# One RWKV time-mix layer on TensorE and VectorE: stacked fp32r mixing products, a slot table, and first projections run beside the scan

## The chip, the cores and the metric

One NeuronCore of a Trainium2 chip runs the whole kernel. The metric is the device time of one execution in microseconds. TensorE does the matrix products (PE in the rows, PEld its weight loads), VectorE (DVE), ScalarE (ACT) and GpSimd (POOL) the elementwise work, and SyncE (SP) issues the transfers.

## The reference, cut to what matters

Three cross-attention layers come first and are not touched. The last layer is an RWKV block over x of 4 batches, 512 steps and 512 features:

```python
xa  = ln1(x);  sx = shift(xa) - xa
xxx = tanh((xa + sx * maa_x) @ maa_w1).reshape(b, l, 5, 32)
xxx = einsum('blfd,fde->blfe', xxx, maa_w2)          # "mixing products"
xk, xw, xv, xr, xg = xa + sx * (maa_stack + xxx)     # one for each of five names
w = exp(-exp(time_decay + tanh(xw @ td_w1) @ td_w2))
r, k, v, g = xr @ Wr.T, xk @ Wk.T, xv @ Wv.T, silu(xg @ Wg.T)
for t: a = k_t v_t^T;  out_t = r_t (u * a + s);  s = a + w_t * s   # 32 heads of 16 x 16
x1 = x + groupnorm(out) * g @ Wo.T
xc = ln2(x1);  sx2 = shift(xc) - xc
out = x1 + sigmoid((xc + sx2 * ffn_r) @ Wfr.T) * (relu((xc + sx2 * ffn_k) @ Wfk.T)**2 @ Wfv.T)
```

## The kernel before

`time_mix` keeps features on the 128 partitions, in four feature tiles (`ft`) of 512 steps. For each batch b there is one *scan* of 64 *slots*: slot i treats feature tile i // 16 and value column j = i % 16. In a slot TensorE spreads a row of v into a PSUM tile `wide` (`spread_pair`, two slots at a time, four slots ahead, from the split v_hi and v_lo), VectorE multiplies it by k (`outer`, L2213) and runs the recurrence over the 512 steps (L2229), GpSimd multiplies the state by r (L2104), and TensorE sums four such results into `got` (`gather_quad`, L1826). After the fourth slot of the next feature tile, VectorE adds the bonus (`finish`, L2207).

All other work of the layer runs *beside* a scan, on the engines' own in-order queues. Each engine's program is a set of generators that yield slot numbers; `Beside.take(i)` runs everything due by slot i. Beside scan b run: the gate g of b (`gates`), group norm, output product and feed-forward of b-1 (`rest`), and the norm, the mixing and k, w, v, r of b+1 (`projections`). For b = 0 the projections run before the first scan, in a stretch called the *prologue* here; after the last scan `rest(3)` runs alone (the *tail*).

Every side product on TensorE takes one of two PSUM banks in turn (`use`): product n waits until product n-2 has been read out, by ScalarE or VectorE (`TAKER`). A *quarter* is one output tile of a 512 x 512 projection: four fp32 matmuls of 128x512 in one bank (L1694, L1702). Each fp32 matmul shows as two records.

The twenty mixing products of a batch (five names f by four feature tiles) are fp32 matmuls with a contraction of 32 (L1710, L1712). VectorE then adds the `maa` column and multiplies by sx (L2157), GpSimd adds xa (L2059), and the result lies in `mixed[f % 2]`. They are issued four in a row, at slots 22, 24, 43, 53 and 60. The four quarters of r are all issued at slot 61, ahead of the last gather of the scan.

Big weights of 1 MB each (`w_big`, two buffers) are loaded by SP in the order of use. All constants are waited for together (`s_const`) before any engine of the layer starts.

Of the kernel before, what the change touches and what calls it, by code (L numbers as in the profile page):

```python
# [11 lines left out]
P = 128  # L12
B = 4
# [1536 lines left out]
def time_mix(nc, dram, spill, out):  # L1550
# [8 lines left out]

    NAMES = ("k", "w", "v", "r", "g")  # L1560
# [4 lines left out]
    WIDE = 5  # L1565
    with ExitStack() as ctx:
# [3 lines left out]
        def sem(what):  # L1570
# [14 lines left out]
        w_maa2 = sb("w_maa2", [P, D])  # L1585
        w_two = sb("w_two", [96, D])
# [7 lines left out]
        xn = {k: sb(f"xn_{k}", [P, QT, D]) for k in ("a", "c")}  # L1594
        xa = {k: sb(f"xa_{k}", [P, FT, T + 1]) for k in ("a", "c")}
        sx = xn
        mixed = [sb(f"mixed{i}", [P, FT, T]) for i in range(2)]
        lora = sb("lora", [P, T])
        lora_two = sb("lora_two", [96, T])
# [5 lines left out]
        spread_raw = y_j[0].rearrange("p (j m) -> p j m", m=P)  # L1605
# [17 lines left out]
        s_bn, s_mv, s_var, s_rstd, s_shift, s_xn, s_first, s_sx = (  # L1623
            sem(n) for n in ("bn_stats", "bn_aggr", "variance", "rstd", "shift_ready", "xn_ready", "first_column", "difference"))

        s_zs, s_z, s_mix, s_dec = sem("z_scaled"), sem("z_ready"), sem("mix_ready"), sem("decay_ready")

# [4 lines left out]
        weights = [(name, 0) for name in ("k", "v", "r")]  # L1632
# [20 lines left out]
        def of(what, b, i):  # L1653
            return bank[number[what, b, i] % 2]

        consts = ((ident[:, :], "ident"), (vec[:, :], "vec"), (before[:, :, :, :, :], "before"), (spread_raw, "spread"), (w_maa1[:, :, :], "maa1"), (w_maa2[:, :], "maa2"),
                  (w_two[:, :], "two"), (w_td1[:, :, :], "td1"), (gather[:, :, :], "gather"), (heads[:, :], "heads"), (heads_out[:, :], "heads_out"),
                  (heads_in[:, :], "heads_in"), (heads_back[:, :], "heads_back"), (s0[:, :, :, :], "s0"))
        CONSTS = len(consts)
# [3 lines left out]
        def _(pe):  # L1663
# [11 lines left out]
            def weight(name, b):  # L1675
                n = W_AT[name, b]
                pe.wait_ge(s_w[n % 2], 16 * (n // 2 + 1))
                return w_big[n % 2]

            def turn(k, b):  # L1680

                pe.wait_ge(s_xn, QT * (LN[k, b] + 1))
                for ft in range(FT):
                    dst = use("turn_" + k, b, ft)
                    for qt in range(QT):
                        last = pe.transpose(dst[:, qt * P:qt * P + P], xn[k][:, qt, ft * P:ft * P + P], ident[:, :])  # L1686
                    last.then_inc(s_summed, 1)
# [17 lines left out]
            def projections(b):  # L1705
                def mix_in(f):
                    for ft in range(FT):
                        dst, at = use("maa2", b, FT * f + ft), slice(ft * P, ft * P + P)
                        if f < 4:
                            pe.matmul(dst[:, :], w_maa2[32 * f:32 * f + 32, at], lora[32 * f:32 * f + 32, :], start=True, stop=True).then_inc(s_summed, 1)  # L1710
                        else:
                            pe.matmul(dst[:, :], w_two[64:96, at], lora_two[64:96, :], start=True, stop=True).then_inc(s_summed, 1)  # L1712

                def ready(f):
                    pe.wait_ge(s_mix, FT * (5 * b + f + 1))

                yield 8
                turn("a", b)
                yield 18
                pe.wait_ge(s_z, FT * (b + 1))  # L1720
                for i, (lo, hi, row) in enumerate(((0, 128, 0), (128, 160, 64))):
                    dst = use("maa1", b, i)
                    for ft in range(FT):
                        last = pe.matmul(dst[row:row + hi - lo, :], w_maa1[:, ft, lo:hi], mixed[1][:, ft, :], start=(ft == 0), stop=(ft == FT - 1))
                    last.then_inc(s_summed, 1)
                yield 22
                pe.wait_ge(*took("maa1", b, 1))
                mix_in(0)
                yield 24
                mix_in(1)  # L1730
                for o, slot in enumerate((25, 26, 28, 29)):
                    yield slot
                    ready(0)
                    feature_major("k", b, o, mixed[0])
                yield 32
                ready(1)
                dst = use("td1", b, 0)
                for ft in range(FT):
                    last = pe.matmul(dst[0:64, :], w_td1[:, ft, :], mixed[1][:, ft, :], start=(ft == 0), stop=(ft == FT - 1))
                last.then_inc(s_summed, 1)  # L1740
                yield 33
                pe.wait_ge(*took("td1", b, 0))
                for o in range(FT):
                    dst = use("td2", b, o)
                    pe.matmul(dst[:, :], w_two[0:64, o * P:o * P + P], lora_two[0:64, :], start=True, stop=True).then_inc(s_summed, 1)
                yield 43
                mix_in(2)
                for o, slot in enumerate((48, 49, 50, 52)):
                    yield slot
                    ready(2)  # L1750
                    feature_major("v", b, o, mixed[0])
                yield 53
                mix_in(3)
                yield 60
                mix_in(4)
                for o in range(FT):
                    yield 61
                    ready(3)
                    feature_major("r", b, o, mixed[1])

            def gates(b):
                for o, slot in enumerate((1, 3, 10, 11)):
                    yield slot
                    pe.wait_ge(s_mix, FT * (5 * b + 5))
                    feature_major("g", b, o, mixed[0])

            def rest(b):
                t = act_t[b % 2]
                yield 0
                for ft in range(FT):  # L1770
                    pe.wait_ge(s_og, FT * b + ft + 1)
                    pe.matmul(use("mean", b, ft)[:, :], heads_out[:, :], t["v"][:, ft, :], start=True, stop=True).then_inc(s_summed, 1)  # L1772
                yield 4
# [5 lines left out]
                yield 9  # L1779
                pe.wait_ge(s_rs, 4 * (b + 1))  # L1780
                for ft in range(FT):
                    pe.matmul(use("back", b, ft)[:, :], heads_back[32 * ft:32 * ft + 32, :], t["w"][32 * ft:32 * ft + 32, 1, :], start=True, stop=True).then_inc(s_summed, 1)  # L1782
                for qt, slot in enumerate((16, 17, 20, 21)):
                    yield slot
                    pe.wait_ge(s_gated, FT * (b + 1))
                    time_major("o", b, qt, t["g"])
                yield 30
                turn("c", b)
                for o, slot in enumerate((36, 37, 40, 41)):
                    yield slot  # L1790
                    pe.wait_ge(s_km, FT * (b + 1))
                    feature_major("fk", b, o, mixed[0])
                for qt, slot in enumerate((42, 44, 45, 46)):
                    yield slot
                    pe.wait_ge(s_rm, FT * (b + 1))
                    time_major("fr", b, qt, mixed[1])
                for qt, slot in enumerate((54, 56, 57, 58)):
                    yield slot
# [31 lines left out]
            def bonuses(b):  # L1830
                for ft in range(FT):
                    yield N * ft + 7
# [4 lines left out]
            pe.wait_ge(s_const, CONSTS * 16)  # L1837
            pe.wait_ge(s_spread, 1)
            Beside(projections(0)).take(END)
            for b in range(B):  # L1840
                side = Beside(bonuses(b), gates(b), *([rest(b - 1)] if b else []), *([projections(b + 1)] if b + 1 < B else []))
# [13 lines left out]
        def _(sp):  # L1855
# [12 lines left out]
            sp.dma_start(xn["a"][:, :, :], spill["x"][0]).then_inc(s_xa_in, 16)  # L1868
            for dst, name in consts:
                sp.dma_start(dst, dram[name]).then_inc(s_const, 16)  # L1870
            for n, (name, b) in enumerate(weights):
                weight()
                if name == "g" and b + 1 < B:
                    sp.wait_ge(*took("maa2", b, 5 * FT - 1))
                    sp.dma_start(xn["a"][:, :, :], spill["x"][b + 1]).then_inc(s_xa_in, 16)
# [13 lines left out]
        def _(act):  # L1889
# [8 lines left out]
            def normed(k, b, src, qt):  # L1898
# [3 lines left out]
                act.activation(xn[k][:, qt, :], src[:, qt, :], ACT.Identity, bias=shift[n % 2][:, qt, :], scale=rstd[n % 2][:, qt, :]).then_inc(s_xn, 1)  # L1902

            def first_column(k, b):
                act.activation(xa[k][:, :, 0:1], before[:, b, 0 if k == "a" else 1, :, :], ACT.Copy).then_inc(s_first, 1)

            def projections(b):
                t = act_t[b % 2]
                for qt, slot in enumerate((6, 6, 7, 7)):
                    yield slot  # L1910
                    normed("a", b, xn["a"], qt)
                for ft, slot in enumerate((10, 10, 11, 11)):
                    yield slot
# [417 lines left out]
```

## Time and profile before

| what | value |
|---|---|
| median of three runs | 5123.62 us (5123.6 to 5130.14) |
| the profiled execution: its own time, its span | 5126.78 us, 5124.9 us |
| busy over the whole span: PE, DVE, ACT, POOL | 4483.5, 2983.8, 2353.8, 2006.7 us |
| granted TensorE clock, mean over the span | 0.913 of full speed |
| the layer's first transfer is issued at | 3962.89 us |

"Busy" counts the records of an engine; matmul records overlap. The granted clock is given as a share of 2.4 GHz, and 0.5 is its lower level of 1.2 GHz. In a timeline row the first number is the start, the second the length of the merged instructions, and the bracket the idle time before them with what ended it. Names lose their buffer numbers, and some are cut: `mix_w_maa` is `w_maa1` or `w_maa2`.

### The profile page before, as it was taken

How to read it: one execution, taken by the hardware profiler on the slowest of the kernel's cores; microseconds unless marked ns; L12 is line 12 of the kernel's file. 1: busy time of each engine (PE TensorE's matmuls, PEld its weight loads, DVE VectorE, ACT ScalarE, POOL GpSimd, SP SyncE). 2: the span in 40 equal slices, each digit the busy share in tenths (PEclk: the TensorE clock that was granted, in tenths of full speed). 3: DMA queues.
4: the chain of work that ended last, by engine and by line, in shares of the span. 5: the costliest groups of instructions: out<-in, count | busy, mean ns of one | idle time of the engine just before them, and what ended most of it. 6: DMA issues, size and time to landing. Idle time of an engine off the chain costs nothing. (4 is left out here: it accounts for less than half of the span.)

```text
span 5124.9 us, 74528 instructions
## 1 busy us (share of the span) xinstructions
PE 4483.5 (87%) x27968; PEld 2799.4 (55%) x27968; DVE 2983.8 (58%) x4439; ACT 2353.8 (46%) x3645; POOL 2006.7 (39%) x1783
## 2 busy tenths in 40 slices
PE   8997799969997799969996999999994788888887
PEld 7886444427785344437885777777773333333332
DVE  2113577734543677725443888888885176655672
ACT  2112377752223477742224888888881122222121
POOL 1112477754523577755334000000003265545462
PEclk9998799989998799989997999999997777888888
DMA  5442433312222333312223111111102100010101
GB/s 205 161 154 101 123 95 101 97 57 86 94 88 75 107 98 97 94 60 95 87 78 129 29 31 52 31 47 28 31 25 104 58 17 30 29 58 33 50 33 49
DMA packets 213149, 386.43 MB, mean 75 GB/s; under 512 B 34496, under 2 KB 78400, under 8 KB 205344
## 3 DMA queue, kind: packets, MB, share of 16 engines
q1 hardware_dynamic: 212768, 381.22, 23.4%
q8 instruction: 255, 4.18, 0.4%
q14 instruction: 126, 1.03, 0.1%
HBM read 278.33 MB, written 102.76 MB: 74 GB/s over the span
## 5 line engine op out<-in xcount | busy, mean ns | idle before, releaser
L730 DVE CUSTOM_DVE_ANT_0 at_unused<-at_score,at_mask 128x1024 f32<-128x1024 f32 x512 | 607.0, 1215 | 294.7 <-PE at_score L556 237.5
L711 ACT ACTIVATE at_probs_t<-at_flat,at_key_bias 128x512 f32<-128x512 f32 x1024 | 649.2, 685 | 265.4 <-PE at_flat L574 255.4
L642 POOL TENSOR_TENSOR at_pair<-at_probs_t 128x512 f32<-128x512 f32 x512 | 642.0, 1287 | 161.5 <-ACT at_probs_t L711 150.8
L1037 DVE CUSTOM_DVE_ANT_0 at_probs<-at_score,at_mask 128x1024 f32<-128x1024 f32 x512 | 617.5, 1220 | 108.5 <-PE at_score L888 82.4
L903 PE MATMUL at_half<-at_ident,at_probs 128*128 128x128 f32 x4096 | 568.9, 283 | 58.0 <-issue 44.0
L996 ACT ACTIVATE at_probs<-at_probs,at_low 128x1024 f32<-128x1024 f32 x512 | 594.3, 1161 | 0.2 <-DVE at_low L1037 0.2
L903 PEld LDWEIGHTS at_half<-at_ident,at_probs 128*128 128x128 f32 x4096 | 452.7, 144 | 186.2 <-DVE at_probs_t L1027 93.2
L574 PE MATMUL at_flat<-at_q_st,at_k_st 128*128 128x512 f32 x1024 | 422.4, 454 | 31.6 <-ACT at_probs_t L711 18.1
L2104 POOL TENSOR_TENSOR mix_y<-mix_r_t,mix_state 128x512 f32<-128x512 f32 x256 | 327.2, 1280 | 302.7 <-DVE mix_state L2229 241.1
L992 ACT COPY at_probs_t<-at_half 128x512 f32<-128x512 f32 x608 | 348.4, 590 | 164.8 <-PE at_half L903 157.1
L981 POOL COPY at_v<-at_v_all 128x128 f32<-128x128 f32 x32 | 9.4, 296 | 973.7 <-PE at_head_out L918 973.7
L574 PEld LDWEIGHTS at_flat<-at_q_st,at_k_st 128*128 128x128 f32 x1024 | 173.5, 188 | 380.2 <-ACT at_probs_t L711 224.8
L556 PE MATMUL at_score<-at_k_st,at_q_st 128*128 128x512 f32 x1024 | 316.9, 427 | 70.4 <-ACT at_ident_r L694 46.0
L1694 PE MATMUL mix_bank<-mix_mixed,mix_w_big 128*128 128x512 f32 x640 | 329.1, 669 | 25.5 <-DVE mix_r_t L2166 11.5
L1027 DVE COPY at_probs_t<-at_half 128x512 f32<-128x512 f32 x416 | 286.1, 688 | 88.7 <-PE at_half L903 87.1
L1295 ACT ACTIVATE ff_hid<-ff_half,ff_vec 128x512 f32<-128x512 f32 x128 | 88.3, 690 | 524.2 <-PE ff_half L40 524.2
L2229 DVE TENSOR_TENSOR_SCAN mix_state<-mix_w_t,mix_s,mix_wide 128x512 f32<-128x512 f32 x256 | 325.2, 1270 | 0.0
L556 PEld LDWEIGHTS at_score<-at_k_st,at_q_st 128*128 128x128 f32 x1024 | 197.7, 200 | 151.0 <-DMA at_key_u<-in_mask_t 46.8
L918 PE MATMUL at_head_out<-at_probs_t,at_v 128*32 128x128 f32 x8192 | 278.3, 277 | 0.0
L583 PE MATMUL at_head_out<-at_probs_t,at_v 128*32 128x512 f32 x2048 | 274.4, 608 | 0.0
L2213 DVE TENSOR_TENSOR mix_wide<-mix_wide,mix_k_t 128x512 f32<-128x512 f32 x256 | 174.7, 684 | 154.8 <-PE mix_wide L1814 154.7
L1694 PEld LDWEIGHTS mix_bank<-mix_mixed,mix_w_big 128*128 128x128 f32 x640 | 132.3, 215 | 216.9 <-issue 195.7
(250 smaller groups left out, 8499.1 us busy)
## 6 DMA issues: line engine op xcount, KB each, us to landing
at_k_st<-spill_k SPq DMA_DIRECT2D x384, 128.0 KB, 2.6
at_q_st<-spill_q SPq DMA_DIRECT2D x576, 64.0 KB, 2.3
ff_w_fc<-in_w_fc SPq DMA_DIRECT2D x128, 256.0 KB, 2.7
ff_w_pr<-in_w_pr SPq DMA_DIRECT2D x128, 256.0 KB, 3.0
mix_w_big<-in_m_big SPq DMA_DIRECT2D x32, 1024.0 KB, 4.8
spill_k<-kv_k_hi SPq DMA_DIRECT2D x72, 256.0 KB, 2.0
spill_k<-kv_k_lo SPq DMA_DIRECT2D x72, 256.0 KB, 2.3
spill_v<-kv_v_st SPq DMA_DIRECT2D x72, 256.0 KB, 2.0
```

The lines of the kernel that those rows point to most:

```text
L556: last = pe.matmul(buffer(n, t)[:, 512 * s:512 * s + 512], q_st[n % 3][:, j, qt * P:qt * P + P], k_st[n % 3][:, j, 512 * s:512 * s + 512], ...
L574: pe.matmul(flat[j % 2][:, :], k_st[n % 3][:, j, kt * P:kt * P + P], q_st[n % 3][:, j, :], start=True, stop=True).then_inc(s_flat, 1)
L642: last = pool.tensor_tensor(pair[(4 * n + kp) % 3][:, j, :], probs_t[2 * kp % 4][:, j, :], probs_t[(2 * kp + 1) % 4][:, j, :], ALU.add)
L711: act.activation(probs_t[k % 4][:, j, :], flat[j % 2][:, :], ACT.Exp, bias=key_bias[:, col:col + 1], scale=-1.0).then_inc(s_exp, 1)
L730: dve.tensor_tensor_reduce(out=unused[t % 2][:, :], in0=buffer(n, t)[:, :], in1=mask[b % 2][:, :], scale=1.0, scalar=3.0e38, op0=ALU.add, ...
L903: last = pe.transpose(half[s][:, c * P:c * P + P], probs[t % RING][:, (4 * s + c) * P:(4 * s + c + 1) * P], ident[:, :])
L992: act.copy(probs_t[t // HPG % 2][:, t % HPG, 4 * s:4 * s + 4, :].rearrange("p a b -> p (a b)"), half[s][:, :]).then_inc(s_pta, 1)
L996: act.activation(probs[t % RING][:, :], probs[t % RING][:, :], ACT.Exp, bias=low[m % 2][:, t:t + 1], scale=-1.0).then_inc(s_exp, 1)
L1037: dve.tensor_tensor_reduce(out=probs[t % RING][:, :], in0=score[:, t % 2, :], in1=mask[b % 2][:, t // HPG, :], scale=1.0, scalar=3.0e38, o ...
L1694: last = pe.matmul(dst[:, :], w[:, ft, o * P:o * P + P], x[:, ft, :], start=(ft == 0), stop=(ft == FT - 1))
L2104: pool.tensor_tensor(y_j[4 * (n % 2) + jj][:, :], r[:, ft, :], state[jj][:, 0:T], ALU.mult).then_inc(s_y, 1)
L2229: dve.tensor_tensor_scan(state[n % 4][:, 1:T + 1], act_t[b % 2]["w"][:, ft, :], wide[n % WIDE][:, :], s0[:, b, ft, j:j + 1], ALU.mult, ALU ...
```

## The change

Three things change in `time_mix`, and its inputs with them.

1. A mixing product becomes one fp32r matmul with a contraction of 96. The weights lie in `w_stack` as three blocks of 32 rows (high, low, high) and the tanh outputs in `stack[f % 2]` (high, high, low), so that one pass sums high·high, low·high and high·low. ScalarE makes the high parts and two copies of 32 rows for each name; VectorE makes the low part, 32 rows for each name.
2. The slots of nearly all side work come from one table, `PLAN` (and `PLAN_0` for scan 0), with the readers `LAG` = 1.5 slots later. Mixing products are issued in pairs among other products, r's quarters at 60.4 to 63.5, `mean` and `back` products and the reciprocals are spread out, and the split of v's next tile is made four slots later. Waits on k and r are made for each feature tile.
3. Before scan 0 only the first quarter of k, v and r is computed; the other three of each run in slots 0.5 to 13 of scan 0, and g of batch 0 at 15.5 to 18.5. The mixed inputs of batch 0 lie in tiles of `act_t[1]`, which also holds Wr at first. The second norm's tiles now lie in `act_t[b % 2]["r"]` and `["v"]`.

The core of the diff:

```diff
+    LAG = 1.5
+    PLAN = {
+        "mean": (0, 0.2, 1, 1.2), "g": (0.5, 1.5, 5.5, 9), "var": (5,), "bonus": (6.9, 22.9, 38.9, 54.9), "turn_a": (7.5, 7.6, 7.7, 7.8), "back": (8.5, 8.7, 10, 10.2),
+        "maa1": (14, 15.2), "o": (16, 17.7, 19.5, 21.3), "k": (24, 25.5, 27, 28.5), "turn_c": (28, 28.1, 28.2, 28.3), "td1": (30,), "td2": (31.5, 33.5, 35.1, 36.7),
+        "fk": (32.5, 34, 35.6, 37.2), "fr": (39.4, 41.2, 43, 44.6), "v": (46.5, 48.6, 50.4, 52), "fv": (53.6, 55.7, 57.6, 59), "r": (60.4, 61.5, 62.5, 63.5),
+        "maa2": (19, 19.1, 20.7, 20.8, 22.5, 22.6, 23.2, 23.3, 40.8, 40.9, 42.6, 42.7, 47.9, 48, 49.8, 49.9, 55, 55.1, 57, 57.1)}
+    PLAN_0 = {"v": (None, 0.5, 6, 11), "k": (None, 2, 8, 12), "r": (None, 4, 10, 13), "g": (15.5, 16.5, 17.5, 18.5)}
-        weights = [(name, 0) for name in ("k", "v", "r")]
+        weights = [(name, 0) for name in ("k", "v")]
+        consts += tuple((raw[f][32 * i:32 * i + 32, :], ("maa2", f)) for f in range(5) for i in range(3))
 # TensorE
-                            pe.matmul(dst[:, :], w_maa2[32 * f:32 * f + 32, at], lora[32 * f:32 * f + 32, :], start=True, stop=True).then_inc(s_summed, 1)
+                pe.matmul(dst[:, :], w_stack[:, f, ft * P:ft * P + P], stack[f % 2][:, :], start=True, stop=True).then_inc(s_summed, 1)
+            def first_projections():
...
+                quarter(0, 0, 0)
+                decay_in(0)
+                for ft in range(FT):
+                    mix_in(0, 2, ft)
+                for o in range(FT):
+                    decay_out(0, o)
+                quarter(0, 2, 0)
+                for ft in range(FT):
+                    mix_in(0, 3, ft)
+                quarter(0, 3, 0)
+                for ft in range(FT):
+                    mix_in(0, 4, ft)
+                side = Beside(bonuses(b), quarters(b, 4), *([rest(b - 1)] if b else [quarters(0, f, 1) for f in (2, 0, 3)]),
+                              *([front(b + 1), mixes(b + 1), quarters(b + 1, 0), decays(b + 1), quarters(b + 1, 2), quarters(b + 1, 3)] if b + 1 < B else []))
 # ScalarE
+                for i in range(2):
+                    act.activation(stack[f % 2][32 * i:32 * i + 32, :], lora[rows, f // 4, :], ACT.Copy).then_inc(s_sthi, 1)
+            for f in range(5):
+                act.copy(w_stack[:, f, :], raw[f]).then_inc(s_whi, 1)
 # VectorE
+                dve.tensor_tensor(stack[f % 2][64:96, :], lora[rows, f // 4, :], lora_hi[rows, f // 4, :], ALU.subtract).then_inc(s_stlo, 1)
+                    dve.tensor_tensor(w_stack[32:64, f, :], raw[f][32:64, :], w_stack[32:64, f, :], ALU.subtract).then_inc(s_wlo, 1)
-                dve.wait_ge(*took("r", b, FT - 1))
+                if i % N == 0:
+                    dve.wait_ge(*took("k", b, i // N))
 # GpSimd
-                pool.wait_ge(*took("r", b, FT - 1))
+                    if q % 4 == 0:
+                        pool.wait_ge(*took("r", b, ft))
```

## Rows read from the trace of the kernel before

**Rows 1.** Windows by stage: us, PE, PEld, DVE, ACT, POOL busy, PEclk, DMA share, GB/s.
```profile
3973.20:4094.80 121.60, 98.48 (x193) 38.50 (x193) 18.10 (x30) 24.37 (x42) 34.19 (x30) 0.75 0.15 57
4094.80:4295.00 200.20, 175.94 (x472) 62.45 (x471) 137.46 (x165) 42.36 (x114) 121.23 (x100) 0.74 0.06 22
4295.00:4560.50 265.50, 233.48 (x648) 87.43 (x648) 160.33 (x200) 65.90 (x152) 143.76 (x118) 0.85 0.12 40
4560.50:4826.70 266.20, 233.90 (x648) 87.88 (x648) 160.40 (x200) 65.87 (x152) 143.72 (x118) 0.85 0.11 40
4826.70:5017.70 191.00, 152.72 (x465) 58.06 (x466) 142.00 (x171) 42.99 (x110) 111.78 (x89) 0.81 0.11 38
```

**Rows 2.** Waits in scan 1 (4295 to 4560.5): us in total, times, longest.
```profile
DVE mix_wide L2213 <- PE mix_wide L1814: 39.9, 14, 6.7
...
PEld mix_bank L1710 <- DVE mix_mixed L2157: 7.9, 8, 2.1
```

**Rows 3.** Timeline of TensorE in scan 1, at full clock.
```profile
4459.38 3.70 PE L1694 MATMUL mix_bank<-mix_mixed,mix_w_big 128*128 128x512 f32 x8
4463.01 1.07 PE L1826 MATMUL mix_got<-mix_y,mix_gather 128*32 128x512 f32 x8
4464.00 3.70 PE L1694 MATMUL mix_bank<-mix_mixed,mix_w_big 128*128 128x512 f32 x8
4467.63 0.50 PE L1814 MATMUL mix_wide<-mix_v_hi,mix_spread 32*128 32x512 f32 x2
...
4468.30 3.70 PE L1702 MATMUL mix_bank<-mix_w_big,mix_mixed 128*128 128x512 f32 x8
...
4510.55 3.15 PE L1710 MATMUL mix_bank<-mix_lora,mix_w_maa 32*128 32x512 f32 x6
```

**Rows 4.** Timeline of VectorE: two slots of scan 0, then three adds of `finish`.
```profile
4096.04 1.27 DVE L2229 TENSOR_TENSOR_SCAN mix_state<-mix_w_t,mix_s,mix_wide 128x512 f32<-128x512 f32 x1
...
4097.81 1.27 DVE L2229 TENSOR_TENSOR_SCAN mix_state<-mix_w_t,mix_s,mix_wide 128x512 f32<-128x512 f32 x1
...
4143.82 0.67 DVE L2207 TENSOR_TENSOR mix_v_t<-mix_got,mix_ruk 128x512 f32<-128x512 f32 x1
...
4295.04 0.69 DVE L2207 TENSOR_TENSOR mix_v_t<-mix_got,mix_ruk 128x512 f32<-128x512 f32 x1 [16.61 <-PE mix_got L1826]
...
4371.72 0.69 DVE L2207 TENSOR_TENSOR mix_v_t<-mix_got,mix_ruk 128x512 f32<-128x512 f32 x1 [8.88 <-PE mix_got L1826]
```

**Rows 5.** Timeline of TensorE in the attention output stage: fp32r products of 128 rows.
```profile
3894.97 0.39 PE L38 MATMUL on_bank<-on_wo_hi,on_o_hi 128*128 128x512 f32 x1
3895.20 0.39 PE L39 MATMUL on_bank<-on_wo_lo,on_o_hi 128*128 128x512 f32 x1
```

**Rows 6.** Timeline of the prologue: first and last of 15 constant transfers, then three engines.
```profile
3962.89 0.32 SPq L1868 DMA_DIRECT2D mix_xn_a<-spill_x  x1
...
3969.67 0.43 SPq L1870 DMA_DIRECT2D mix_s<-in_m_s  x1
...
3973.21 0.62 ACT L2008 CAST mix_spread<-mix_y 128x512 fp32r<-128x512 f32 x1 [62.88 <-DMA mix_s<-in_m_s]
...
4002.46 0.59 ACT L1894 ACTIVATE mix_lora_two<-mix_bank 32x512 f32<-32x512 f32 x1 [2.95 <-PE mix_bank L1724]
...
4094.84 1.30 DVE L2213 TENSOR_TENSOR mix_wide<-mix_wide,mix_k_t 128x512 f32<-128x512 f32 x2 [19.91 <-PE mix_wide L1814]
```

**Rows 7.** One window of ten microseconds in scan 1, columns as in group 1.
```profile
4405.00:4415.00 10.00, 10.00 (x20) 3.24 (x20) 4.17 (x6) 0.00 (x0) 4.33 (x4) 0.57 0.00 1
```

**Rows 8.** Timeline of TensorE in scan 1: the first quarter of o.
```profile
4364.67 5.92 PE L1702 MATMUL mix_bank<-mix_w_big,mix_g_t 128*128 128x512 f32 x8 [6.35 <-POOL mix_g_t L2066]
```

**Rows 9.** Groups by line from 3300 us on: busy us, mean ns, idle before.
```profile
L2059 POOL TENSOR_TENSOR mix_mixed<-mix_mixed,mix_xa_a 128x512 f32<-128x512 f32 x80 | 94.0, 1181 | 64.0 <-DVE mix_mixed L2157 63.7
...
L2157 DVE SCALAR_TENSOR_TENSOR mix_mixed<-mix_bank,mix_vec,mix_xn_a 128x512 f32<-128x512 f32 x80 | 58.0, 741 | 122.2 <-PE mix_bank L1710 117.0 <-PE mix_bank L1712 4.6
...
L1905 ACT ACTIVATE mix_xa_c<-mix_before 128x4 f32<-128x4 f32 x4 | 0.8, 198 | 0.0
```

More of the change, by code:

```diff
@@ L1761, in gates, with lora_in @@
[L1761 to L1765, printed above, removed]
+            def lora_in(b, i):
+                lo, hi, row = ((0, 128, 0), (128, 160, 64))[i]
+                pe.wait_ge(s_z, FT * (b + 1))
+                dst = use("maa1", b, i)
+                for ft in range(FT):
+                    last = pe.matmul(dst[row:row + hi - lo, :], w_maa1[:, ft, lo:hi], mixed[1][:, ft, :], start=(ft == 0), stop=(ft == FT - 1))
+                last.then_inc(s_summed, 1)
@@ new lines, in front, with mixes, quarters @@
+            def front(b):
+                for ft in range(FT):
+                    yield at("turn_a", b, ft)
+                    turn("a", b, ft)
+                for i in range(2):
+                    yield at("maa1", b, i)
+                    lora_in(b, i)
+            def mixes(b):
+                for f in range(5):
+                    for ft in range(FT):
+                        yield at("maa2", b, FT * f + ft)
+                        mix_in(b, f, ft)
+            def quarters(b, f, first=0):
+                for o in range(first, FT):
+                    yield at(NAMES[f], b, o)
+                    quarter(b, f, o)
@@ L1901, in normed @@
                     act.wait_ge(s_shift, n + 1)
[L1902 to L1913, printed above, removed]
+                act.activation(turned(k, b)[0][:, qt, :], src[:, qt, :], ACT.Identity, bias=shift[n % 2][:, qt, :], scale=rstd[n % 2][:, qt, :]).then_inc(s_xn, 1)
@@ new lines, in stacks, with quarters, quarter @@
+            def stacks(b):
+                for f in range(5):
+                    yield (16.8, 17, 30.5, 34.5, 46)[f]
+                    stack_of(b, f)
+            def quarters(b, f, first=0):
+                for o in range(first, FT):
+                    yield at(NAMES[f], b, o, LAG)
+                    quarter(b, f, o)
+            def quarter(b, f, o):
+                if f == 4 and o == 0 and b >= 2:
+                    act.wait_ge(s_end, QT * (b - 1))
+                take(NAMES[f], b, o, act_t[b % 2][NAMES[f]][:, o, :], ACT.Silu if f == 4 else ACT.Copy)
@@ L1952, in rest @@
             def rest(b):
                 t = act_t[b % 2]
-                for ft, slot in enumerate((2, 2, 4, 4)):
-                    yield slot
+                for ft in range(FT):
+                    yield at("mean", b, ft, LAG + 1)
                     if ft == 0:
@@ L2007, in _ @@
             act.wait_ge(s_const, CONSTS * 16)
+            for f in range(5):
+                act.copy(w_stack[:, f, :], raw[f]).then_inc(s_whi, 1)
             act.copy(spread[:, :, :], spread_raw).then_inc(s_spread, 1)
-            Beside(projections(0)).take(END)
+            first_projections()
             for jj in range(4):
@@ L2160, in rest @@
             def rest(b):
                 t = act_t[b % 2]
-                for ft, slot in enumerate((1, 1, 3, 3)):
-                    yield slot
+                for ft in range(FT):
+                    yield at("mean", b, ft, LAG)
                     if ft == 0:
```

471 lines of the change are left out of this document (268 added, 203 removed).

## Prediction

> **What bounds the kernel now.** I first cut the layer into stages by the windows view: the prologue, 121.6 us from the landed constants to the first slot, then scans 0 to 3 with 200.2, 265.5, 266.2 and 191.0 us, then the tail [rows 1]. The reader should see that no engine is full in a scan: in scan 1 TensorE shows 233.5 us of 265.5 busy at a mean granted clock of 0.85, VectorE 160.3, GpSimd 143.8. Next I read the waits. VectorE, whose recurrence sets the pace, waits 39.9 us in scan 1 for spread products, which stand behind side products in TensorE's queue, and TensorE's weight loads wait 7.9 us for VectorE to empty a bank of a mixing product [rows 2]. So the two engines take turns in holding each other up, with TensorE the more loaded.
>
> Busy time is not work here, as records overlap and the clock changes, so I priced TensorE's work by start-to-start distances at full clock [rows 3]: a quarter 4463.01 - 4459.38 = 3.63 us, a gather of four 0.99, a pair of spreads 0.67, a single fp32 product about 0.9 (three products' six records in 3.15, with a hand-over of the bank). Scan 1 holds 35 quarters' worth (32 quarters, two first-mixing products, one td1): 127 us; 16 other single products: 15; 20 mixing products: 18; 16 gathers: 16; 30 spread pairs: 20; 32 transposes, each a quarter of a product's columns, and the variance: 8. Together 204 us. At the mean clock of 0.85 that takes 240 us, and 25.5 us of the scan remain as idle. This split, work over clock plus idle, is what I forecast with. VectorE's floor is lower: slots follow each other in 1.77 us where nothing is in the way (4097.81 - 4096.04, [rows 4]), 113 us for 64.
>
> The Trainium skill (Trainium Kernel Development and Optimization, Performance Expectations) calls matmul busy time a bad metric because matmuls are pipelined. The trace bears that out with 233.5 us busy against 204 us of work; taken at its busy time the same scan would have only 32 us to win from better packing, and the sum by it would leave a scan at 233.5 - 13 + 32 = 252 us, close to the first rival's.
>
> **The mixing products.** No product of 96 fp32r rows is in the trace. The nearest are 128-row fp32r products, 0.23 us apart at full clock [rows 5]; from below 0.17 (half of a pair of 32-row spreads), from above 0.46, the same product at half clock. I take 0.23. Twenty products fall from 18 to 4.6 us: 13.4 us, call it 13, for each of four batches, and the bounds change a batch by 1 to 5 us. In scans 1 and 2 the work becomes 204 - 13 = 191 us. At 0.85 that is 225 us.
>
> Added for it in each batch: 12 ScalarE casts and copies of 32 or 128 rows at 0.6 us, 7 us (the 32-row tanh takes 0.59, [rows 6]; ScalarE is 25% busy), and five VectorE differences of 32 rows at 0.7, 3.5 us beside 160. VectorE idles 105 us in a scan, so I charge nothing; without that cover it is 3.5 us a scan.
>
> **The slot table.** TensorE's clock is at 0.57 in a window where it is wholly busy [rows 7], so it runs at 1.2 GHz for most of it: stalls and a lower clock go together in this scan. What the table takes away in scan 1: the first quarter of o waits 6.35 us for GpSimd's gated tile [rows 8], and the last gather of that tile, queued behind o, costs VectorE 8.9 [rows 4]. The chain before o now begins a slot or so earlier and ends at slot 13.2 for a product due at 16, so I count 6 us gone. Of the 7.9 us of bank waits of mixing products I count 6 gone, since pairs now stand between other products. At the scan's end VectorE now waits 16.6 us because all r quarters precede the last gather [rows 4]. The three left ahead of it (11 us against 5 us of slots 61 to 63) should leave it some 5. But r's fourth quarter now follows the gather, and high, low and first spread of the next scan come after it: cast 0.6, cast 0.6, difference 1.3, spread 0.7. TensorE idles about 3 us more there. Idle: 25.5 - 12 + 3 = 16.5 us. With fewer stalls the clock should rise a little; I take 0.865: 191 / 0.865 + 16.5 = 237 us, so 28 us less in scan 1 and as much in scan 2.
>
> Scan 3 has no mixing. It keeps its work and loses the wait at o and some of VectorE's waits for the gather: 8 us, with bounds of 0 and 16.
>
> **The first projections.** Prologue: up to the second tanh nothing changes, 4002.46 + 0.59 - 3973.21 = 29.8 us after the constants [rows 6]. Then casts and copies, 1.8. Eight mixing products are paced by GpSimd's adds of 1.18 us [rows 9], 10.7 with the first product's way there: 42.3. VectorE's step, 0.74, is inside that. Then at full clock td1 3.6, products of f = 2 3, td2 5 (each of its four products needs two exponentials of some 0.6), v 3.6, f = 3 with four adds 6.5, r 3.6, f = 4 with four adds 7, v_lo and the first spreads 2.8: 77.4 us in all, an estimate from these rows. k's quarter lies beside the adds. If the four quarters here run at half clock, 14 more: 92. I take 82, as the prologue's mean clock is 0.75 [rows 1]: 39.6 us less than 121.6. Against that, SP issues 29 transfers where it issued 15. They are (3969.67 - 3962.89) / 14 = 0.48 us apart [rows 6]; 14 more delay the start by 6.7 us, as every engine waits for all constants. The five casts of weights (3 us on ScalarE) hide behind the norm of the first tile; their VectorE differences behind the way to the tanh. Net -33 us, with bounds of -23 and -38.
>
> The Trainium skill (DMA: Bandwidth & Descriptors, Anatomy of one DMA) gives a fixed cost of about 2.0 us to each DMA on GpSimd's path. Paid one after another that would be 28 us, an estimate from the page, and a net of -12. The trace speaks against it: fifteen transfers are issued in 6.8 us and all have landed 3.5 us after the last issue [rows 6].
>
> Scan 0: nine quarters come in, 33 us, all before slot 13, and 13 us of mixing go. Up to slot 19 TensorE now has 15 quarters' worth, 54 us, and about 15 of spreads, gathers and transposes. That is 69 against 37 before, nearly without a gap and so I take it mostly at full clock: 75 us, where the first 20 slots took 47.7 (to 4143.8, [rows 4]): +27. The rest held 97 us of work in 151; with 84 it takes 131 in proportion: -20; the shorter wait at the end -4. Net +3, bounds -8 and +15. Weights do not stall it: g's load is issued when k is done at slot 12, and a quarter of r and two first-mixing products stand before g.
>
> Tail: four tiny edges of 0.2 us [rows 9] now come ahead of the feed-forward mixing: +0.5.
>
> **Sum.** -33 + 3 - 28 - 28 - 8 + 0.5 = -93.5 us. The profiled execution took 5126.8 us (span 5124.9), so it would take 5033. The median shown is 3.2 us below that execution: 5030 us.
>
> **Rivals.** (1) The work goes, the packing does not improve: two banks and in-order queues only move the stalls, as the fine table ties each product to a reader 1.5 slots later. Scans 1 and 2: 191 / 0.85 + 25.5 = 250 us, -15 each; scan 0 +12, scan 3 0, prologue -33: -51, 5073 us. For it: TensorE's work and VectorE's busy time now overlap to (204 + 160) / 265.5 = 1.37 in scan 1, and the forecast asks for (191 + 163) / 237 = 1.49 of the same two engines. Against it: the 6.35 and 16.6 us stalls have plain causes that the table removes.
>
> (2) TensorE keeps its upper clock and runs near its floor: clock 0.95, idle 10: 211 us a scan, -54 each; scan 0 -8, scan 3 -16, prologue -38: -170, 4954 us. For it: quarters in an unbroken row run at full clock in scan 1 [rows 3].
>
> (3) Slower: the lighter work lets TensorE pause more often, and the granted clock falls. Scan 0, the lightest of those with mixing, has 0.74 now [rows 1]. At 0.74 and with all idle kept, scans 1 and 2 take 191 / 0.74 + 25.5 = 284 us, +18 each; with +15 in scan 0 and -23 in the prologue that is +28, 5152 us. With the forecast's other terms as they are it decides from about 0.74 down. Against it: 0.85 holds at 88% busy, and the table takes long pauses away. The Trainium skill (TensorE: Matmul & The Clock Gate, A second HAM failure mode: psum-queue depth-cycling) says that cycling through banks with small pauses between groups of matmuls makes the clock swing between its levels. The trace agrees that it swings, from 0.57 [rows 7] to the full clock of [rows 3] inside one scan, and short products in two banks are of that kind.
>
> **Chances and range.** Forecast 0.55, rival 1 0.2, rival 2 0.18, rival 3 0.05, other 0.02. The forecast's own range is 5000 to 5060 (scans 1 and 2 between 223 and 252, with prologue and scan 0 against each other). The range for 8 in 10 reaches over rival 1 and to rival 2: 4955 to 5085. A measurement of this kernel can tell 0.2%, 10 us, from no change. Faster by more: all of the first three cases, 0.93. Within it 0.03. Slower 0.04, rival 3 less its mild end.
>
> **What would show it.** In the profile after: mixing products as one record each, 0.2 to 0.25 us apart at full clock; the first slot 75 to 95 us after the constants, which land about 6.7 us later; scan 0 195 to 215 us with a dense first third at full clock; scans 1 and 2 near 237 with a clock of 0.85 or more; no wait of o for GpSimd over 2 us; VectorE's wait for the last gather about 5 us, followed by a new wait of 5 or more for the first spread. A clock below 0.8 in scans 1 and 2, or waits for spreads still at 40 us there, would make the prediction wrong.

## The result and the profile after

The changed kernel takes 5039.3 us (median of 4 runs, 5036.2 to 5056.3) against 5126.1 us of the kernel before on the same chip: a ratio of 0.984, interval 0.982 to 0.985. The forecast was 5030. The stages after (prologue, scans 0 to 3, tail), in the columns of [rows 1]:

```profile
3973.66:4056.30 82.64, 50.07 (x101) 20.29 (x101) 27.08 (x40) 29.25 (x50) 35.04 (x30) 0.69 0.13 50
4056.30:4247.93 191.63, 174.24 (x517) 64.43 (x517) 141.31 (x170) 52.76 (x133) 122.58 (x100) 0.85 0.10 39
4247.93:4494.85 246.92, 208.98 (x629) 80.44 (x629) 163.12 (x205) 74.12 (x166) 145.30 (x118) 0.90 0.12 43
4494.85:4740.40 245.55, 209.18 (x629) 80.75 (x629) 162.58 (x205) 74.16 (x166) 145.29 (x118) 0.90 0.12 43
4740.40:4927.44 187.04, 148.72 (x473) 56.34 (x473) 142.49 (x171) 44.32 (x114) 112.22 (x89) 0.84 0.11 40
4927.44:5035.10 107.66, 77.12 (x168) 32.90 (x168) 24.39 (x35) 25.64 (x39) 21.76 (x17) 0.79 0.13 49
```

Against [rows 1], measured (forecast): prologue -39.0 (-39.6), constants +5.0 (+6.7), scan 0 -8.6 (+3), scan 1 -18.6 and scan 2 -20.7 (-28 each), scan 3 -4.0 (-8), tail +0.5 (+0.5): the layer, its constants included, is 85 us shorter, where 93.5 were forecast. The profiled executions differ by 89.6 us, as the layer's first transfer is also issued 4.5 us earlier (at 3958.35, before at 3962.89), which is no part of the change. By the forecast's own split, scan 1 is 191 / 0.90 = 212 us of work and 35 us idle; the forecast had a clock of 0.865 and 16.5 idle. The clock rose more than expected, and the idle time rose where it was to fall; by the profile's busy time it rose too, from 32.0 us to 37.9.

The longest waits of VectorE, then of TensorE, in scan 1 (line that waits, releaser, us in total, times, longest):

```profile
DVE mix_v_t L2352 <- PE mix_got L1875: 18.8, 2, 9.9
DVE mix_wide L2360 <- PE mix_wide L1863: 17.6, 8, 6.2
DVE mix_xc L2323 <- PE mix_bank L1732: 15.9, 3, 5.8
DVE mix_g_t L2340 <- PE mix_bank L1732: 10.7, 4, 5.3
DVE mix_stack L2268 <- ACT mix_lora_hi L1979: 8.6, 1, 8.6
...
PE mix_bank L1740 <- POOL mix_mixed L2149: 9.5, 1, 9.5
PE mix_wide L1863 <- DVE mix_state L2375: 7.2, 6, 2.4
PE mix_bank L1732 <- DVE mix_mixed L2280: 5.4, 4, 2.7
```

(The first row also holds the wait that ends scan 0.) Spreads fell from 39.9 us to 17.6 [rows 2], and o no longer waits for GpSimd [rows 8]. But there is a new pause of 9.5 us, ahead of the first-mixing product L1740, and it too waits for GpSimd. TensorE and GpSimd around it in the timeline:

```profile
4305.37 0.72 PE L1863 MATMUL mix_wide<-mix_v_lo,mix_spread 32*128 32x512 f32 x2
4315.57 6.08 PE L1740 MATMUL mix_bank<-mix_mixed,mix_w_maa 128*128 128x512 f32 x8 [9.48 <-POOL mix_mixed L2149]
...
4313.02 1.27 POOL L2174 TENSOR_TENSOR mix_g_t<-mix_k_t,mix_g_t 128x512 f32<-128x512 f32 x1
4314.25 1.27 POOL L2149 TENSOR_TENSOR mix_mixed<-mix_mixed,mix_xa_a 128x512 f32<-128x512 f32 x1
```

The 20 us around it in the windows view:

```profile
4298.00:4318.00 20.00, 8.10 (x29) 3.10 (x29) 13.21 (x16) 6.77 (x14) 20.00 (x19) 0.72 0.15 53
```

GpSimd is busy for all 20 us: the table puts four differences, four additions, four gated products and a low split of v into slots 9.5 to 13.2, besides the y product of each slot, and the fourth addition (L2149) starts only at 4314.25, behind a gated product. The product after the pause takes 6.08 us; the same product takes 3.70 in scan 0 (at 4106.37), where TensorE came to it from a row of quarters. So a pause costs again in the clock behind it. The windows of the pause, of the product, and of the 4.4 us after it have a granted clock of 0.54, 0.60 and 1.00:

```profile
4306.00:4315.50 9.50, 0.09 (x1) 0.00 (x0) 6.49 (x7) 0.41 (x2) 9.50 (x10) 0.54 0.01 2
4315.57:4321.60 6.03, 6.03 (x10) 2.40 (x10) 0.00 (x0) 0.20 (x1) 4.83 (x4) 0.60 0.00 0
4321.60:4326.00 4.40, 4.40 (x14) 1.28 (x14) 1.36 (x2) 1.43 (x4) 0.00 (x0) 1.00 0.00 0
```

(The Trainium skill, TensorE: Matmul & The Clock Gate, A second HAM failure mode: psum-queue depth-cycling, tells of a clock that swings between its two levels because TensorE pauses briefly and often between groups of matmuls. The rows here agree only in the swing: there is one pause of 9.5 us, not many brief ones.)

The end of scan 0, VectorE in the timeline:

```profile
4247.93 0.69 DVE L2352 TENSOR_TENSOR mix_v_t<-mix_got,mix_ruk 128x512 f32<-128x512 f32 x1 [9.87 <-PE mix_got L1875]
4254.80 1.30 DVE L2360 TENSOR_TENSOR mix_wide<-mix_wide,mix_k_t 128x512 f32<-128x512 f32 x2 [6.18 <-PE mix_wide L1863]
```

The wait for the last gather is 9.9 us here and 8.9 after scans 1 and 2 (16.6 in [rows 4], 5 forecast), and the new wait for the first spread, 6.2, is there as forecast. Two mixing products in a row take 0.73 us and a single one takes 0.47, so the two stand some 0.26 apart (0.23 priced):

```profile
4421.69 0.73 PE L1749 MATMUL mix_bank<-mix_stack,mix_w_stack 96*128 96x512 f32 x2
4427.64 0.47 PE L1749 MATMUL mix_bank<-mix_stack,mix_w_stack 96*128 96x512 f32 x1 [0.54 <-ACT mix_g_t L1946]
```

### The profile page after: what moved, and what is told of

Its sections match the earlier page's. It is cut to its first block and busy times, and to the rows that moved or that the text cites. A ratio compares the mean times of both kernels' runs of the same rounds, so it can differ in the third digit from the quotient of the medians.

```text
span 5035.1 us, 74797 instructions
## 1 busy us (share of the span) xinstructions
PE 4376.1 (87%) x27888; PEld 2763.1 (55%) x27888; DVE 3002.3 (60%) x4464; ACT 2387.2 (47%) x3710; POOL 2012.6 (40%) x1783
## 5 line engine op out<-in xcount | busy, mean ns | idle before, releaser
L1724 PE MATMUL mix_bank<-mix_mixed,mix_w_big 128*128 128x512 f32 x544 | 269.4, 645 | 22.9 <-DVE mix_mixed L2337 12.7
L1237 POOL CAST ff_pr_hi<-ff_w_pr 128x512 fp32r<-128x512 f32 x128 | 85.6, 669 | 379.0 <-PE ff_four L40 379.0
L918 PEld LDWEIGHTS at_head_out<-at_probs_t,at_v 128*32 128x32 f32 x8192 | 209.4, 110 | 44.0 <-issue 43.7
```

The source lines that it names most:

```text
L918: last = pe.matmul(head_out[32 * j:32 * j + 32, qt * P:qt * P + P], v[p][:, kt, :], probs_t[qt % 2][:, j, kt, :], start=(kt == 0), stop=(k ...
L1724: last = pe.matmul(dst[:, :], w[:, ft, o * P:o * P + P], x[:, ft, :], start=(ft == 0), stop=(ft == FT - 1))
```

## Experiments

Layers are compared from ScalarE's first instruction after the constants to the end, as the layer starts some us earlier or later in runs in which nothing ahead of it differs (that instruction at 3973.66 in the changed kernel, at 3980.50 and 3981.58 in two with the same constants). Each layer is that of one profiled execution, and a stage whose program is the same can differ by some 2 us (scan 1: 246.9 us, and 248.7 with only the first projections undone). Ratios are to the kernel before, which took 5125.0 to 5126.2 us beside each group of runs.

**The three parts.** First projections undone (the same edit on TensorE and ScalarE, for k, v and r):

```diff
-                quarter(0, 0, 0)
+                for o in range(FT):
+                    quarter(0, 0, o)
...
-*([rest(b - 1)] if b else [quarters(0, f, 1) for f in (2, 0, 3)])
+*([rest(b - 1)] if b else [])
```

> The changed kernel with all four quarters of the first k, v and r back in the prologue; table and stacked products kept. My split (work over clock): nine quarters of 3.63 us return to the prologue, 33 us at full clock and 40 at the clock of 0.8 that such a stretch has; of them about 15 us come back from scan 0, whose first 20 slots took 62.7 us after and 47.7 before: prologue 82.6 to about 120, scan 0 192 to about 175, in all +18 to +25, 5057 to 5064 us. The rival for this part: scan 0 is bound by TensorE's work, so all 33 us come back from it and the total moves by less than 8 us, under 5047. Scans 1 to 3 stay within 2 us of 247, 246 and 187 in both.

Products of 32 rows in fp32 again:

```diff
-                pe.matmul(dst[:, :], w_stack[:, f, ft * P:ft * P + P], stack[f % 2][:, :], start=True, stop=True)
+                pe.matmul(dst[:, :], w[rows, ft * P:ft * P + P], lora[rows, f // 4, :], start=True, stop=True)
```

> The changed kernel with the mixing products as fp32 products of 32 rows again, without casts, stacks and their differences, and with 15 transfers of constants; table and first projections kept. My split: 13 us of TensorE's work come back in each of scans 0 to 2, at the clock of 0.85 to 0.90 some 14 us each, the prologue +5 (most of its products are hidden behind GpSimd's adds) and the constants 4.7 earlier: about +42, 5080 us, and TensorE's idle time stays as it is. The rival, that the scans are held by hand-overs and not by work: idle time shrinks in exchange, the scans grow by 5 us each, in all +10 to +15, 5047 to 5053 us.

Both edits, so the table alone:

> The table alone: products of 32 rows in fp32 and all first projections in the prologue. If the three parts add up, this stands at after plus the two other results: about 5039 + 42 + 22 = 5103 us, so the table is worth some 23 us by itself, in the waits for the gated tile and at the scans' ends. Rival: the table pays only with light products, since it leaves each of them 1.5 slots to its reader; then it is no better than the kernel before, 5120 us or more, and the parts do not add up.

Measured: 5072.2 us (0.990, 0.988 to 0.992), 5055.4 (0.988, 0.986 to 0.990) and 5083.9 (0.992, 0.990 to 0.994). First prologue, scan 0, scan 1 and scan 2 without the first projections, then scans 1 and 2 without the products, then prologue and scans 0 to 2 with the table alone:

```profile
3980.50:4094.20 113.70, 81.13 (x173) 34.03 (x173) 27.06 (x40) 34.62 (x59) 35.02 (x30) 0.77 0.10 39
4094.20:4280.53 186.33, 151.58 (x445) 55.08 (x445) 141.88 (x170) 48.97 (x124) 122.39 (x100) 0.76 0.10 38
4280.53:4529.25 248.72, 211.01 (x629) 81.83 (x629) 163.11 (x205) 74.35 (x166) 145.30 (x118) 0.89 0.12 43
4529.25:4774.82 245.57, 209.26 (x629) 80.73 (x629) 162.56 (x206) 74.16 (x166) 145.23 (x118) 0.90 0.12 43
```

```profile
4243.74:4493.45 249.71, 218.66 (x649) 83.66 (x649) 159.56 (x200) 66.33 (x154) 144.28 (x118) 0.90 0.12 43
4493.45:4745.96 252.51, 218.88 (x649) 83.69 (x649) 159.02 (x200) 66.32 (x154) 144.32 (x118) 0.90 0.12 42
```

```profile
3982.95:4099.60 116.65, 93.42 (x193) 36.73 (x193) 18.13 (x31) 24.50 (x42) 33.76 (x30) 0.79 0.08 34
4099.60:4287.34 187.74, 159.08 (x465) 57.76 (x465) 136.90 (x166) 41.26 (x112) 121.37 (x100) 0.79 0.10 39
4287.34:4536.98 249.64, 218.59 (x649) 83.75 (x649) 159.55 (x201) 66.36 (x154) 144.32 (x118) 0.90 0.12 43
4536.98:4789.52 252.54, 218.87 (x649) 83.72 (x649) 159.02 (x201) 66.37 (x154) 144.39 (x118) 0.90 0.12 42
```

Layers: before 1151.7, table alone 1104.1, table with first projections 1081.0, table with products 1089.0, all 1061.4. The table is worth 47.6 us (with it go the other changes of part 2 and the moved tiles; 5.0 us of it lie in the prologue, 121.6 to 116.7), the first projections 23.0 to 27.6, the products 15.1 to 19.6 less 5.0 for their constants; the parts nearly add up. My own expectations missed all three: 5057 to 5064, 5080 and 5103 us were expected, with 23 us for the table. (Without the first projections the layer also starts 6.8 us later, so the profiled execution grows by 34.4 us and the layer by 27.6.) The rival for the products was nearer: the 13 us that return to TensorE cost scan 1 only 2.8 us and scan 2 7.0, and TensorE's busy time in scan 1 grows by 9.7, so the work had mostly turned into idle time. In scan 0 it went the same way: nine quarters come in, busy time rises by 22.7 us, the scan by 5.3. The first 20 slots, to the first add of `finish`, without the nine quarters and with them:

```profile
4094.20:4153.05 58.85, 38.34 (x111) 14.26 (x111) 42.42 (x55) 18.86 (x41) 37.04 (x31) 0.61 0.12 49
4056.31:4119.05 62.74, 59.62 (x183) 23.25 (x183) 41.72 (x54) 22.64 (x50) 37.29 (x31) 0.94 0.13 51
```

TensorE is busy 21 us more there and the stretch is 3.9 us longer: idle time went, and the granted clock is 0.94 in place of 0.61. What moved scans 1 and 2 is the table, by 15.8 and 13.7 us, and with it alone the clock is already 0.90. Scan 3 has no mixing product and still is 2.4 us longer without the new ones; that is left open.

**What holds scans 1 and 2.** g's fourth quarter out of the chain before the pause:

```diff
-"g": (0.5, 1.5, 5.5, 9)
+"g": (0.5, 1.5, 5.5, 11.6)
```

> The changed kernel with the fourth quarter of g at slot 11.6 of the table instead of 9, behind the two products that spread the variance back. Theory: the 9.5 us pause of TensorE ahead of the first-mixing product comes from the chain before it; with the quarter out of the way the gated tile is ready some 4 us earlier, GpSimd comes to its additions earlier, and the pause shrinks to about 5: -3 to -4 us in each of scans 1 and 2, in all -7, 5032 us. Rival: GpSimd is full in these slots whatever the order, the pause stays at 9 and the total within 3 us of 5039.

The input of the first-mixing product on VectorE (GpSimd's additions and ScalarE's scalings go):

```diff
+                for ft in range(FT):
+                    yield (10.6, 11.6, 12.1, 12.6)[ft]
...
+                    dve.scalar_tensor_tensor(mixed[1][:, ft, :], xn_a[:, ft, :], column["maa_x"](ft), xa_a[:, ft, 1:T + 1], ALU.mult, ALU.add).then_inc(s_z, 1)
```

> The changed kernel with the input of the first-mixing product made by one VectorE instruction per tile (difference times weight plus input) instead of a ScalarE scaling and a GpSimd addition. Theory: TensorE's 9.5 us pause in slot 14 is GpSimd's queue, twelve side operations of 1.1 to 1.3 us and a v_low in five slots; with four of them gone the pause shrinks to 4 us or less, the clock behind it stays up, and scans 1 and 2 lose 5 to 8 us each: 5023 to 5029 us. Rival: the pause is only a place where slack shows, VectorE pays four operations of 0.8 us and the next wait takes over: scans 1 and 2 stay within 2 us, 5035 to 5043 us.

Measured: 5036.3 us (0.983, 0.981 to 0.985) and 5029.2 (0.981, 0.980 to 0.983). Scan 1 in the windows view and the first-mixing product in the timeline, with the late g:

```profile
4249.02:4495.97 246.95, 212.16 (x629) 81.11 (x629) 163.15 (x205) 74.32 (x166) 145.13 (x118) 0.90 0.12 43
```

```profile
4316.64 6.08 PE L1740 MATMUL mix_bank<-mix_mixed,mix_w_maa 128*128 128x512 f32 x8 [5.54 <-POOL mix_mixed L2149]
```

The same two with VectorE's input:

```profile
4246.48:4486.64 240.16, 207.80 (x629) 79.92 (x629) 169.48 (x210) 71.69 (x162) 142.61 (x114) 0.91 0.12 44
```

```profile
4309.51 4.98 PE L1740 MATMUL mix_bank<-mix_mixed,mix_w_maa 128*128 128x512 f32 x8
```

With the late g the pause shrinks by 4 us and the scan by nothing: the product starts 67.6 us into the scan in both kernels, as GpSimd's last addition sets it; the quarter only fills the pause. (Scan 3 lost 6.8 us, 187.0 to 180.2; the total moved less than the runs scatter.) With four operations taken from GpSimd the product starts 63.0 us into the scan, without a wait of its own, and scans 1 and 2 take 6.8 and 3.2 us less, though VectorE is busy 6.4 more in scan 1. So GpSimd's queue is shown for this stall. The pause is not all gone: TensorE now waits for VectorE, ahead of the spread in front of the product, and the product still takes 4.98 us and not 3.70:

```profile
4308.37 0.79 PE L1863 MATMUL mix_wide<-mix_v_hi,mix_spread 32*128 32x512 f32 x1 [4.19 <-DVE mix_state L2371]
```

LAG 1.0 and 2.0:

> The changed kernel with LAG 1.0 instead of 1.5: each reader of a side product stands half a slot earlier in its engine's queue. Rival 1 of the prediction names the fixed distance of 1.5 slots and the two banks as what keeps TensorE waiting; then a bank comes free up to half a slot (1.9 us) earlier for each pair of products and scans 1 and 2 lose 5 to 10 us each: 5020 to 5030 us. The other theory (work and GpSimd's queue, not the distance): readers now wait in front of their products as often as TensorE waited for them, VectorE's own waits for the bank rise, and the total is the same or up to 15 us more, 5036 to 5055 us.

> The changed kernel with LAG 2.0. With 1.0 VectorE stood in front of unfinished products (o 24.0 us and the bonus 9.5 in scan 1) and the total rose by 28 us. Theory now: VectorE's in-order waits for products, not TensorE's work, hold the scans; half a slot more of distance takes 5 to 10 us of them away per scan, while banks come free later: 5015 to 5030 us. Rival (1.5 is the balance): banks held half a slot longer stop TensorE for as much, scans 1 and 2 grow by 5 us or more: 5045 to 5060 us.

Measured: 5067.5 us (0.988, 0.987 to 0.990) and 5030.0 (0.982, 0.980 to 0.983). Two of VectorE's waits in scan 1 with LAG 1.0, then with 2.0:

```profile
DVE mix_xc L2323 <- PE mix_bank L1732: 24.0, 4, 17.1
DVE mix_ruk L2346 <- PE mix_bank L1884: 9.5, 2, 8.3
```

```profile
DVE mix_wide L2360 <- PE mix_wide L1863: 21.1, 8, 6.2
DVE mix_xc L2323 <- PE mix_bank L1732: 9.3, 3, 4.8
```

The distance matters, but not as rival 1 had it, and LAG 1.0 fell outside both expectations. A shorter one, which frees banks sooner, puts VectorE in front of unfinished products of o (24.0 us against 15.9) and of the bonus (9.5 against 2.6), while its waits for spreads fall (17.6 to 8.9): scans 1 and 2 gain nothing, 246.9 and 249.0, and scan 3 grows from 187.0 to 208.3. A longer one brings scans 1 and 2 to 239.3 and 239.0. That this is less waiting of readers is not shown, as LAG also moves GpSimd's readers, while the additions that feed the first-mixing product have fixed slots. With LAG 2.0 the last two gated products (L2174) come behind the fourth addition (L2149):

```profile
4312.14 1.26 POOL L2149 TENSOR_TENSOR mix_mixed<-mix_mixed,mix_xa_a 128x512 f32<-128x512 f32 x1
4313.35 2.50 POOL L2174 TENSOR_TENSOR mix_g_t<-mix_k_t,mix_g_t 128x512 f32<-128x512 f32 x2
4313.45 5.39 PE L1740 MATMUL mix_bank<-mix_mixed,mix_w_maa 128*128 128x512 f32 x8 [3.72 <-POOL mix_mixed L2149]
```

The pause falls from 9.5 us to 3.7, and the product starts 61.6 us into scan 1 instead of 67.6 (61.5 instead of 67.1 in scan 2). So 6.0 of the 7.6 us that scan 1 gains, and 5.6 of the 6.5 of scan 2, are won up to that product: most of what LAG 2.0 gives there is the same stall of GpSimd's queue.

**The ends of scans.** The next scan's first spreads and outer product ahead of the last gather (ScalarE's and GpSimd's splits of v move with them):

```diff
+                    elif i % 2 == 0 and b + 1 < B:
+                        spread_pair(b + 1, i + 4 - SLOTS)
...
+                    elif b + 1 < B:
+                        outer(b + 1, 0)
```

> The changed kernel with the next scan's high and low split of v, its first two pairs of spreads and its first outer product issued in the last slots of a scan, ahead of the last gather and of r's last quarter; the finish of the last tile stays where it is. If the wait for the first spread (6.2 us at each of three boundaries) is on the path, each boundary loses 5 to 6 us: -15 to -18, 5021 to 5024 us, and the wait for the last gather stays near 9. Rival: TensorE has the same work to do, and what VectorE gains at the boundary it loses in the next slots: -5 or less, 5034 us or more.

And the last gather and finish also in the next scan:

```diff
+                        gather_quad(*((b, i // 4 - 1) if i > 4 else (b - 1, QUADS - 1)))
...
-                    if j == 3 and ft:
+                    if j == 3 and (ft or b):
```

> The scans run on without a gap: next scan's split of v, its spreads and outer product as in the run with early spreads, and also the last gather and the finish of the last tile now stand in slots 1 and 3 of the next scan, as between two tiles of one scan; the chain to the gated tile is 2 slots later in the table. Theory: the wait for the last gather, 9 to 12 us at each of three boundaries with early spreads, goes too, and TensorE fills it: 8 us a boundary beside the run with early spreads, about 5008 us; the later chain also takes the gated products out of GpSimd's full slots, another 5 in scans 1 and 2, 4998 us. Rival: TensorE's queue is the limit, the removed wait comes back as waits for spreads in the next 20 slots, and the total stays within 6 us of 5032.

Measured: 5032.4 us (0.982, 0.981 to 0.984) and 5009.9 (0.978, 0.976 to 0.980). With early spreads the layer is 13.0 us shorter than the changed kernel's, between the two expectations: at the first boundary the wait of 6.2 is gone, but the wait for the last gather is 12.0 in place of 9.9. Running on, the layer takes 1030.7 us, 17.8 less again, so the rival fell. This edit also puts mean, var and back up to 3.1 slots later in the table, and with that the pause ahead of the first-mixing product falls from 9.0 us to 3.7; how the 17.8 us divide between the two was not separated. At the first boundary what is left of VectorE's wait is for the products of the mean:

```profile
4257.59 0.69 DVE L2314 SCALAR_TENSOR_TENSOR mix_r_t<-mix_bank,mix_v_t 128x512 f32<-128x512 f32 x1 [7.47 <-PE mix_bank L1820]
```

**Together.** Running on, VectorE's input, and the stacked weights in 5 transfers; then with LAG 2.0 as well:

```diff
-        consts += tuple((raw[f][32 * i:32 * i + 32, :], ("maa2", f)) for f in range(5) for i in range(3))
+        consts += tuple((raw[f], ("maa2", f)) for f in range(5))
```

> The scans run on without a gap, the input of the first-mixing product is made on VectorE, and the weights of the mixing products come in 5 transfers of 96 rows instead of 15 of 32. If the three add up: 5010 - 8 - 4.7 = 4997 us. If VectorE's four operations and the later chain meet the same slots, the second part gives nothing: 5005 us. The start: first constants' wait 10.8 us instead of 15.3.

> The combined kernel with LAG 2.0. If VectorE's in-order waits hold the scans it stands 5 to 15 us under the combined kernel, 4982 to 4992 us; if 1.5 is the balance between the bank and its reader, 5 to 15 us above it.

Measured: 4995.0 us (0.975, 0.973 to 0.976) and 5007.0 (0.976, 0.974 to 0.978). The first is 44 us under the changed kernel, and its median meets the sum of the parts, 4997 us, though not by the parts alone. Against running on alone the layer gains 7.2 us where 8 were put in, the constants 1.2 where 4.7 were, and 5.7 us are an earlier issue of the layer's first transfer (3956.13 against 3961.81). In the layer the two parts were worth 30.8 and 11.9 us, and together give 38.0: they nearly add up. The second's layer is the same, 1024.3 us against 1023.4; the 12 us between the medians lie ahead of it, as its first transfer is issued at 3967.84 and not at 3956.13. What the longer distance gave the changed kernel (9.7 us in the layer) it does not give here, neither as I expected nor as the rival did. That fits the reading above: the additions which LAG 2.0 let pass sooner are no longer on GpSimd. Scans 1 and 2 in the first (from `finish` to `finish`, which now stands in slot 3 of the next scan):

```profile
4253.61:4486.82 233.21, 210.14 (x630) 80.96 (x629) 169.32 (x210) 70.61 (x161) 142.99 (x114) 0.91 0.14 49
4486.82:4715.56 228.74, 204.48 (x630) 79.29 (x629) 167.74 (x208) 71.78 (x162) 142.99 (x114) 0.93 0.13 46
```

## Why the prediction was right or wrong

The total came out 9 us above the forecast, inside its own range. That the profiled execution came within 4 us, 5037.15 against 5033, is luck: inside the layer misses of both signs met (scan 0 11.6 us better, scans 1 to 3 together 20.7 worse), which with the small ones leaves 8.1 us, and an earlier start of the layer, which no term forecasts, took 4.5 of these away.

**Prologue: held.** 82.6 us against 82, and 31.1 us come back when the quarters do (113.7). The clock that I put between its two levels was mixed: k's and r's quarters take 6.29 and 6.68 us, td1 and v's quarter 3.65 and 3.67. The constants cost 5.0 us, not 6.7: I took the 14 issues to delay the landing one for one. The last small slices land 2.1 us after issue, where the last constant before took 3.5.

**Scan 0: the step that failed is "Up to slot 19 TensorE now has 15 quarters' worth".** The finish in slot 19 needs only what stands ahead of the gather that TensorE issues in slot 17, and there three quarters of g stand behind it:

```profile
4114.22 3.70 PE L1724 MATMUL mix_bank<-mix_mixed,mix_w_big 128*128 128x512 f32 x8
4117.85 1.06 PE L1875 MATMUL mix_got<-mix_y,mix_gather 128*32 128x512 f32 x8
4118.84 3.70 PE L1724 MATMUL mix_bank<-mix_mixed,mix_w_big 128*128 128x512 f32 x8
```

Twelve quarters' worth gives 75 - 11 = 64 us, and 62.7 were measured, at a clock of 0.94 as assumed. The rest took 128.9 where 127 were forecast. The +27 itself failed deeper than by its count: it sets the new work against the old time of these slots (47.7 us, counted from the first recurrence; 49.0 from the first product, as the 62.7 are). With the table and without the nine quarters the slots already take 58.9, and the quarters add only 3.9.

**Scans 1 and 2: the step that failed is the term 191 / 0.865 + 16.5.** It makes every microsecond of work that leaves TensorE more than a microsecond of time. With the old 204 us of work the same term gives 252 us, and the table alone took 249.6 and 252.5; so what did not come is the 15 us for the lighter products. Put back, they cost 2.8 and 7.0. The sum for the table met, its terms did not: a clock of 0.90 and more idle time stand where 0.865 and less idle time were forecast. Dividing by the mean clock also overcounts, since that mean holds the pauses, in which TensorE does nothing (0.54 in the pause of 9.5 us): before, 204 / 0.85 = 240 us of work stands against 233.5 us busy. The two stalls that I took out did not simply go. The wait of o was GpSimd's queue, and I checked that the chain ends in time, not how much GpSimd has to do in those slots: with the first-mixing product moved from slot 18 to 14, the queue now stops that one, for 9.5 us in place of 6.35. The wait for the last gather fell to 9, not 5. Rival 1's 250 us were nearer to the 247 and 246 than my 237, and its first half is right, that stalls move; its place for it, the banks, is not borne out, as LAG 1.0 frees them sooner and gains nothing there. Its scan 0, +12, missed by more than mine.

The table is nevertheless where scans 1 and 2 gained, with the clock at 0.90 by the table alone: rival 3's fall of the clock did not come, and rival 2's 0.95 came only in part. (The Trainium skill, Trainium Kernel Development and Optimization, Performance Expectations, calls matmul busy time a bad metric of how close a kernel is to its roofline, because matmuls are pipelined. The runs here show something beside that: it was a bad price too, as 9.7 us less of it in scan 1 were worth 2.8 us.)

**Scan 3** gained 4.0 where I had 8, within my bounds; with one quarter of g moved it gains 10.8, with LAG 1.0 it loses 17.4. It is set by placements that I had not priced one by one.

## What to carry to other kernels

Where several in-order engines hold each other up, work taken from the busiest one is worth only what experiments show, here a fifth to a half; look first for what each engine stands in front of. When a product is moved earlier, count the operations of every engine that feeds it in the slots before it, not only the length of the chain. Two edits that gain at the same place are one gain: taking the additions from GpSimd and letting them pass sooner both shortened one stall, and together gave no more. Look at loops that drain at their ends: running on from scan to scan, with the chain to o some two slots later, took 31 us from the layer, more than any other single edit added to the changed kernel, and removed no work.

## What was not expected of the hardware

The weights in 5 transfers of 192 KB instead of 15 of 64 KB were issued in 2.31 us instead of 6.93, yet ScalarE started 14.05 us after the first issue instead of 15.3. The issue and landing rows of the changed kernel, then of the combined one:

```profile
mix_y<-in_m_maa SPq DMA_DIRECT2D x15, 64.0 KB, 2.1
```

```profile
mix_y<-in_m_maa SPq DMA_DIRECT2D x5, 192.0 KB, 4.5
```

The queue's time went, but the transfers now land 4.5 us after issue, so most of the gain of 4.6 us was given back in the transfers themselves (10.8 us were expected). In the combined kernel with LAG 2.0, whose 5 transfers are the same, ScalarE started 15.16 us after the first issue: there nearly all of it was given back.
